# A decoder layer on one core: the first loads of three stages moved into the stage before

**Profile.** The page is one execution under the profiler, slowest core; times in us unless marked ns, Lnnn a source line. Parts: engine busy times, 40 slices in busy tenths (PEclk is TensorE's granted clock), DMA queues, the critical chain, the costliest instruction groups (busy, mean ns, idle before and its releaser), DMA issues. The chain is left out here.

```text
span 1538.1 us, 25151 instructions
## 1 busy us (share of the span) xinstructions
PE 1314.0 (85%) x8380; PEld 985.3 (64%) x8381; DVE 956.6 (62%) x1703; ACT 676.9 (44%) x1237; POOL 542.6 (35%) x460
## 2 busy tenths in 40 slices
PE   3898656759999999739999999869899999999995
PEld 1344356758888888528777778746566666666553
DVE  4899759758999999626666666746411222112296
ACT  2655349937777777622344433321022222222214
POOL 2566500014555555513332333202234444444211
PEclk9999878779999999869999999979999999999998
DMA  3699686643333333032233222141011111111264
GB/s 91 154 236 252 203 229 191 182 142 97 97 97 95 95 95 90 20 96 73 73 100 100 82 63 67 38 147 34 35 51 55 58 55 58 55 58 55 67 193 137
DMA packets 147327, 158.24 MB, mean 103 GB/s; under 512 B 63440, under 2 KB 112176, under 8 KB 145712
## 3 DMA queue, kind: packets, MB, share of 16 engines
q1 hardware_dynamic: 134320, 123.63, 27.6%
q0 software_dynamic: 8320, 29.37, 7.4%
q10 hardware_dynamic: 4608, 4.20, 0.8%
HBM read 104.72 MB, written 42.99 MB: 96 GB/s over the span
## 5 line engine op out<-in xcount | busy, mean ns | idle before, releaser
L2525 DVE TENSOR_TENSOR hidden<-unit_psum,gate 128x352 f32<-128x352 f32 x72 | 37.8, 525 | 210.2 <-ACT gate L2488 210.2
L1938 POOL TENSOR_TENSOR scores<-scores,score_max 128x1024 f32<-128x1024 f32 x32 | 60.7, 1896 | 191.3 <-DVE score_max L1867 191.3
L2456 PE MATMUL unit_psum<-wd,hiddenT 128*128 (+1 forms) x432 | 111.9, 395 | 13.9 <-issue 13.0
L478 PE MATMUL proj_psum<-filtered 128*128 128x512 f32 x192 | 91.7, 623 | 35.0 <-DMA filtered<-in_xT 28.4
L549 PE MATMUL proj_psum<-window,toep 128*128 128x128 f32 x512 | 79.9, 327 | 46.5 <-DMA toep<-in_fir 23.3
L1792 ACT ACTIVATE scoresT<-attend_psum 128x512 f32<-128x512 f32 x64 | 38.0, 597 | 177.8 <-PE attend_psum L1685 177.8
L2387 POOL DMA_INDIRECT unit_rows<-x_rows,token_of_slot x72 | 69.8, 970 | 127.0 <-PE unit_psum L2430 104.5
L668 ACT ACTIVATE filtered<-proj_psum 32x512 f32<-32x512 f32 x168 | 98.6, 587 | 32.1 <-PE proj_psum L549 28.0
L549 PEld LDWEIGHTS proj_psum<-window,toep 128*128 128x128 f32 x512 | 76.3, 239 | 50.1 <-issue 46.2
L2394 POOL DMA_INDIRECT outs<-unit_out,choice_of_slot x72 | 71.1, 987 | 99.5 <-DVE unit_out L2530 96.9
L697 DVE SCALAR_TENSOR_TENSOR filtered<-proj_psum,conv_taps,filtered 128x508 f32<-128x508 f32 (+1 forms) x144 | 95.0, 733 | 14.8 <-ACT filtered L596 14.8
(11 more groups left out here) (285 smaller groups left out, 3197.9 us busy)
## 6 DMA issues: line engine op xcount, KB each, us to landing
toep<-in_fir SPq DMA_DIRECT2D x32, 384.0 KB, 4.0
neg_decay_blocks<-in_gw1s POOLq DMA_DIRECT2D x8, 1280.0 KB, 11.2
ndg<-filtered SPq DMA_DIRECT2D x8, 1024.0 KB, 6.0
neg_decay_gram<-ndg SPq DMA_DIRECT2D x16, 512.0 KB, 3.8
ctxT_tiles<-in_ctxT SPq DMA_DIRECT2D x16, 512.0 KB, 3.6
gathered<-outs SPq DMA_DIRECT2D x32, 256.0 KB, 3.0
window<-value SPq DMA_DIRECT2D x32, 192.0 KB, 3.8
filtered<-in_xT SPq DMA_DIRECT2D x8, 512.0 KB, 6.3
```

The lines of the kernel that those rows point to most:

```text
L478: mm = pe.matmul(psum[:, pair_bank(n, p, m % 2), :], wqkv[m // KD][:, k, (m % KD) * 128:(m % KD) * 128 + 128], xT[:, u, k, :], start=(k == ...
L1938: pool.tensor_tensor(sc[:, i % 2, t, :, :], sc[:, i % 2, t, :, :], wide(mx[:, t, :], [128, XH, L], 2), ALU.subtract).then_inc(shifted[t], 1)
L2456: mm = pe.matmul(psum[:, u, DOWN, 0:D], hidT[0:HR[t], u, t, :], M.wd[0:HR[t], bass.ds(chosen["down"], 1), t, :].rearrange("p e n -> p (e n)"),
```

**Starting point.**

| | us |
|---|---|
| median of 3 executions | 1539.08 (1536.37 to 1542.71) |
| profiled execution | 1539.77 |
| span of the profiled execution (first to last instruction) | 1538.1 |
| busy: PE | 1314.0 (85%) |
| busy: PEld | 985.3 (64%) |
| busy: DVE | 956.6 (62%) |
| busy: ACT | 676.9 (44%) |
| busy: POOL | 542.6 (35%) |

**Computes.**

```python
x = _layernorm(x + _L0_attn_ref(x, ...), axis=-1)
x = _layernorm(x + _L0_xattn_ref(ctx_2048, x, mask_BxS2_fk1, ...), axis=-1)
x = _layernorm(x + _L0_ffn_ref(x, ...), axis=-1)

# first part, per head (4 heads of 64), in blocks of 32 tokens
T = jnp.linalg.inv(jnp.eye(chunk, dtype=q.dtype) - attn)
def step(S, inp):
    q_i, k_i, u0, w_i = inp
    local = jnp.where(incl, q_i @ sw(k_i), 0.0)
    u_i = u0 - w_i @ S
    o_i = q_i @ S + local @ u_i
    return (S + sw(k_i) @ u_i, o_i)
paths = jnp.stack([fir_s(v), fir_m(v), fir_l(v), delta_path, v], axis=3)
logits = gelu(concat([hs, stats(paths)]) @ gW1 + gb1) @ gW2 + gb2
o = einsum('blhp,blhpd->blhd', probs, paths)

# second part: 8 heads of 32
src_trans = (src @ W_src.T + b_src) * src_mask[:, :, None]
tgt_trans = (tgt @ W_tgt.T + b_tgt) * tgt_mask[:, :, None]
src_key, src_val = jnp.split(src_trans, 2, axis=2)
out = concat([tgt, softmax(q @ k.T / sqrt(32)) @ v]) @ W_out.T + b_out

# third part: top 2 of 8 experts, and one shared expert
y = einsum('te,teh->th', cw, eo) + silu(xf @ wg_s) * (xf @ wu_s) @ wd_s
```

**Patch.** All tiles that two stages need at once are put at fixed places in one tensor, `M.arena`, of 128 partitions with 5120 values each, which lives as long as the program. The arena takes over from tensors that belonged to one stage: the filters' `products` and `toep`; mixing's keys, queries, products, inverses and solver blocks; attention's source weights, contexts and masks; routing's first shared tiles and `choice_in_row`; the experts' `unit_rows` and `gathered`. Mixing and attention share one PSUM tensor.

- Filters' tail: after the store of the inverses, SP loads products, keys and queries of the first pair, waits for the store, and loads the first pair's inverses in both layouts, eight small transfers, behind two blanks that POOL now writes there. SP waits for all of it before the stage ends. In mixing, the loads of pair 0 are left out.
- Mixing's drain: SP loads `w_src` and the first two contexts and masks in turn 17, when the last pair's inverses, keys and products have been read. PE makes attention's first keys in turn 18, between the outputs of the last two pairs, into the bank in which attention expects them. In attention these loads and those keys are left out.
- Attention's tail: SP loads the first two shared tiles between the stores of the last units, and waits for them; in routing those two loads are left out.
- Routing's end: POOL waits for the finished `token_of_slot`, issues the first two gathers and waits for them; in the experts' stage those are left out.

```diff
+def context_keys(pe, M, bank, u):
+    tiles, n = context_tiles(M)[0], 2 * L
+    for m in range(KD):
+        for k in range(CTX // 128):
+            mm = pe.matmul(bank[:, m * n:m * n + n], source_weights(M)[:, k, m * 128:m * 128 + 128], tiles[:, u, k, :],
+                           start=(k == 0), stop=(k == CTX // 128 - 1))
+    return mm
...
             sp.dma_start(M.inv_dram.rearrange("b h (c i) j -> (b h) c i j", i=CB), inv[:, :, :, :]).then_inc(inv_stored, 16)
-            sp.wait_ge(inv_stored, 16)
             for u in range(2):
                 sp.wait_ge(qk_stored[u], 32 * (NBLK // 2))
+
+            n = 2 * L
+            sp.dma_start(arena(M, 1024, 2, H * L), M.ndg_dram[0:2].rearrange("b t n -> t b n")).then_inc(mix_in, 16)
+            for at, src in ((2048, M.kT_dram), (2560, M.qT_dram)):
+                sp.dma_start(arena(M, at, KD, n), src[:, 0:n].rearrange("(k p) n -> p k n", p=128)).then_inc(mix_in, 16)
+            sp.wait_ge(inv_stored, 16)
+            for at, blanks in ((0, 1), (3072, 2)):
+                sp.wait_ge(mix_blank, blanks)
+                for c in range(NC):
+                    rows = slice(c * CB, c * CB + CB)
+                    sp.dma_start(arena(M, at, 2, H, L)[rows, :, :, rows].rearrange("t b h c -> t (b h) c"),
+                                 M.inv_dram[0:2, :, rows, :].rearrange("b h t c -> t (b h) c")).then_inc(mix_in, 16)
+            sp.wait_ge(mix_in, 16 * (3 + 2 * NC))
...
+            for g in range(2):
+                pool.wait_ge(inv_row[g], CB - 1)
+            pool.memset(arena(M, 0, 1024), 0.0).then_inc(mix_blank, 1)
+            for w in range(2):
+                pool.wait_ge(half_done[w], NFC)
+            pool.memset(arena(M, 3072, 1024), 0.0).then_inc(mix_blank, 1)
...
             def load_keys(j, u):
+                if is_first(j) and u == 0:
+                    return
...
+            def load_contexts(j, u):
+                if isinstance(j, int) and 2 * j + u == PAIRS - 1:
+                    sp.wait_ge(rows_mm, NC * PAIRS)
+                    sp.dma_start(source_weights(M), M.w_srcT_dram.rearrange("(k p) n -> p k n", p=128)).then_inc(context_in, 16)
+                    sp.wait_ge(cross_mm, PAIRS)
+                    sp.wait_ge(scores_mm, PAIRS)
+                    load_context(sp, M, 0, context_in)
+                    load_context(sp, M, 1, context_in)
+
+            staged_pair_loop(sp, PAIRS, (load_contexts, 2), (load_solver, 1), (load_keys, 1), (load_gate, 1), (load_x, 3),
+                             (load_grams, 0))
+            sp.wait_ge(context_in, 5 * 16)
...
+            def first_keys(j, u):
+                if isinstance(j, int) and 2 * j + u == PAIRS - 1:
+                    pe.wait_ge(context_in, 5 * 16)
+                    pe.wait_ge(row_kept, NC * PAIRS)
+                    context_keys(pe, M, psum[:, SOLVE, :], 0).then_inc(context_mm, 1)
...
-            pool.memset(solver[:, :, :, :, :], 0.0).then_inc(blank, 1)
-            pool.memset(inv[:, :, :, :], 0.0).then_inc(blank, 1)
+            pool.memset(solver[:, 1, :, :, :], 0.0).then_inc(blank, 1)
...
-            sp.dma_start(w_src[:, :, :], part(M.w_srcT_dram, NK)).then_inc(w_src_in, 16)
-            load(0)
             for dst, src in ((w_tgt, part(M.w_tgtT_dram, KD)), (w_out, part(M.w_outT_dram, 2 * KD)),
                              (w_router, part(M.w_routerT_dram, KD))):
...
-            load(1)
             for n in range(2, UNITS + 6):
                 if n < UNITS:
                     load(n)
+                if n == UNITS + 2:
+                    wait_filled(sp, "keys", UNITS - 1)
+                    wait_filled(sp, "values", UNITS - 1)
+                    for u in range(2):
+                        sp.wait_ge(x2T_stored[u], 32)
+                    for i in range(2):
+                        sp.dma_start(early_x2T(M)[:, i, :, :], part(M.x2T_dram[:, BLK * i:BLK * i + BLK], KD)).then_inc(early_in, 16)
...
             def keys(i):
-                u = i % 2
-                pe.wait_ge(loaded[u], 32 * (i // 2 + 1))
+                if i == 0:
+                    return
+                pe.wait_ge(loaded[i % 2], 32 * (i // 2))
...
-            share.load(sp, 0)
             load_down(NE, shared_down_in)
-            share.load(sp, 1)
...
+            pool.wait_ge(tokens_made, 1)
+            for n in range(2):
+                gather_rows(pool, M, n).then_inc(first_rows_in[n], 16)
+            for n in range(2):
+                pool.wait_ge(first_rows_in[n], 16)
```

More of the change, by code:

```diff
@@ L1543, in wait_filled @@
         def wait_filled(eng, what, i):
+            before = 1 if BANK[what] == BANK["keys"] else 0
             if i >= 0:
-                eng.wait_ge(filled[BANK[what]], ahead(what, i) + 1)
+                eng.wait_ge(filled[BANK[what]], ahead(what, i) + 1 - before)
         def wait_emptied(eng, what, i):
@@ L1961, in __init__ @@
         self.M, self.first = M, first
-        self.x2T = sb("x2T", [128, 2, KD, BLK])
+        self.x2T = sb("x2T", [128, 2, KD, BLK]) if held is None else held
+        self.held = 0 if held is None else 1
         self.gate = sb("gate", [128, 2, BLK])
@@ L2037, in route @@
         SETS = 2 * B // SET
-        share = SharedExpert(nc, M, signal, ctx, "early", 0)
+        share = SharedExpert(nc, M, signal, ctx, "early", 0, held=early_x2T(M))
         ones = sb("ones", [128, 128])
@@ L2086, in route @@
         table_mm = signal("table_mm")
+        tokens_made = signal("tokens_made")
+        first_rows_in = [signal(f"first_rows_in{n}") for n in range(2)]
         block = ctx.enter_context(nc.Block())
```

110 lines of the change are left out of this document (65 added, 45 removed).

**Estimate beforehand.** TensorE was taken to fill the stages, so only the seams where it stands still could gain: 0.9 + 5.8 + 5.9 = 12.6 us off the profiled 1539.77 gave 1527.2, with a range of 1522.0 to 1536.0.

**After the run.** Change in run time: -1.3%.

| | before | changed |
|---|---|---|
| first measurement, median us | 1540.70 (4 executions, 1536.37 to 1542.71) | 1520.62 (4, 1519.40 to 1524.34) |
| profiled execution, us | 1539.77 | 1524.34 |
| its span, us | 1538.1 | 1522.6 |

The ratio is 0.9873, 95% interval 0.9838 to 0.9908: faster by about 20 us, 1.3%, where the forecast was 12.6 and the range ended at 1522.0. The two profiled executions lie 15.4 us apart. So by the means the change is worth 14.4 us (standard error 0.9), within 2 us of the forecast.

What follows compares the result with a forecast made beforehand.

Steps and rivals of the forecast that it cites:

- 0.9 + 5.8 + 5.9 = 12.6: Gains in us at mixing's start, at attention's head, and at routing's start and the experts' start together, with their sum.
- Filters to mixing: Small loads end the filters' stage, mixing starts 2.8 us later at 320.5, but TensorE starts at 324.3: gain 0.9.
- Attention's head: Weight loads go out earlier, b_out lands at 679.8, queries start at 680.9 and take 3.69 us: gain 5.8.
- over 4: At attention's head, a sign of a wrong forecast: b_out landing over 4 us after its issue.
- The keys in the drain: Mixing's drain: attention's first keys, at most 7.4 us, fit into TensorE's 10.20 us wait and cost nothing.
- Attention to routing: Routing's first matmul starts 3.8 us earlier, but the counts wait for VectorE, so 1.9 is kept.
- Routing to the experts: GpSimd's gather wait ends routing 0.9 us later than VectorE would; TensorE starts at 1107.5: 5.9 with attention to routing.
- How the numbers follow: Closing step on the whole kernel's time: range 1522.0 to 1536.0, chances 0.75 faster, 0.21 within 0.5%, 0.04 slower.
- the upper bounds: All seams at their best: 1.3 + 7.5 + 6.8 = 15.6 us, giving 1524.2; less 2 us, the range's low end 1522.0.
- The tails absorbed: First rival, stage tails: loads moved ahead lengthen the tail before, leaving a gain of 2.2 us, 1537.6; chance 0.10.
- second rival: Attention's first unit: the clock stays low with the keys gone, costing 6.9 us, giving 1534.1, no change; chance 0.11.
- third rival: Loops of mixing and attention slow from sharing one tensor; 4% on TensorE's turn costs 23 us, 1550.2; chance 0.04.

Runs made afterwards that it cites:

- 22 and 54 executions: All executions of the changed kernel (22, median 1524.2 us, mean 1524.3) and of the kernel before, run beside them (54, median 1538.1, mean 1538.7).
- same: The changed kernel run again with no edit, beside the kernel before: 1524.74 us, ratio 0.9909 to the kernel before.
- same2: The changed kernel run again with no edit, on another chip beside other variants: 1528.37 us, ratio 0.9930 to the kernel before.
- same3: The changed kernel run yet again with no edit: 1522.58 us, ratio 0.9886 to the kernel before.
- gate_late: The changed kernel, with TensorE waiting for the gate weights only where it first uses them: 1520.90 us, ratio 0.9881 to the kernel before.

**Why the prediction was right and wrong.**

**Right: the seams, in place and in size.** Forecast 0.9 + 5.8 + 5.9 = 12.6. By marks in all traces that have a move against all that lack it (runs with a further edit at a seam are left out there): 0.6 to 0.7 at mixing's fifth group, 5.4 from mixing's last transposes to the first scores (23.2 against 28.6), 6.7 from the second scores to the experts' transposes (403.7 against 410.5, by the means), 12.7 to 12.8 in all. Only three traces lack the second move, and three the third and fourth, so each of these is good to about 1 us, and that the parts' errors cancel in the sum is partly luck. By the 22 and 54 executions it is 14.4, with a standard error of 0.9; the difference to the marks is not explained.

- Filters to mixing: that SyncE would end the stage, and mixing's start within 0.2, came as forecast. What failed is that the gain was counted at TensorE's first matmul. At the fifth group it depends on when the clock rises, and the times can't tell it from zero.
- Attention's head: the queries were expected 7.5 after the stage's first issue and came after 7.0, by two errors of opposite sign. The seven issues took 2.9 to b_out's, not 4.3, and b_out landed in 3.1, not 2.1. (That less stood in the queue may be why the issues were shorter; no run tests it.) Even 7.0 was a good draw: in same, same2 and same3 b_out took 4.4, 3.5 and 3.8 and the queries came after 8.25, 7.4 and 7.7; over 4 was named as a sign of being wrong, and same shows it. That the queries would run at the low clock (3.69 forecast, 3.75 measured) was right.
- In the kernel before, b_out had landed (684.9) before the keys were done (687.3), so there the keys set the queries and not the seventh load; only with the contexts early does the load set them.
- The keys in the drain cost nothing, as forecast, but they weren't needed for the gain.
- Attention to routing: the counts came 1.8 earlier relative to the stage's start, forecast 1.9, and attention's own length stayed (319.5 from the second scores, 319.6 before).
- Routing to the experts: GpSimd's wait ended the stage, half a microsecond after VectorE (the next stage's first issue came 1.37 after VectorE's last sum, before 0.81); forecast 0.9.

**Wrong: the low end of the range.** The step that failed is the one in "How the numbers follow": "the upper bounds, less 2 us for the runs' spread". The 2 us were too little. The three executions shown had a spread of 6.3 us; the 22 of the changed kernel lie 13.7 apart, with a standard deviation of 4.0, which gives a median of four a standard error of about 2.5, and the medians of six lie 5.8 apart. The first median lies 6.6 under the 1527.2 of the sum: 3.7 is the draw, 1.8 the gain beyond 12.6, and 1.1 the one profiled execution from which the sum started (1539.77, where the 54 have a mean of 1538.7). So the mechanism stood, and what was mis-sized is the allowance for the draw. I also made the sum without asking which of that execution's groups stood at the low clock: it had the slow logits in mixing's drain and lost 1.6 there, which the first profile of the changed kernel did not.

**Rivals.** The tails absorbed 3.5 at the first seam and about half a microsecond at routing's end, no more. The clock did stay low through the queries, but the transposes and scores behind them took 0.67 and 1.17, before 0.60 and 1.17, in same2 1.06 and 1.38, and the sixteen of keys(1) took 3.62 as before; so 0.7 of the second rival's 6.9 came there, and 1.1 in gate_late, the most in any trace. The loops were not slower, in attention to 0.01 us in 80 and in mixing to 0.04 in 328; no run shows the 4% that the third rival was priced with.

**What to carry to other kernels.**

A wait at the head of an engine's list belongs to the first instruction that needs it: by the traces, moving eleven loads a stage ahead was worth 0.6 to 0.7 us at mixing, and one wait moved behind the first groups about three. Where several loads count into one semaphore, the last sets them all; move the ones that the first steps need to the front with a semaphore of their own. Measure a seam from a mark just ahead of it to one just behind it, in several profiles of each kernel: here the stage ahead alone shifted by more than the first seam is worth, and made 2.2 us of a 2.5 us "gain". Before a sum is made from one profile, look at which groups in drains and heads ran at the low clock, and give the range the spread of executions that this makes.

**What the runs showed of the hardware that was not expected.**

The clock's rise after a stage's start is not fixed by the work: with the same program, the same first groups and the same 0.77 us of waiting before the third, the granted clock was 1.00 by TensorE's third group (same2, 5.1 us after its first matmul) or only by its fifth (same, 9.2 us; 0.50 in the third). In same2:

```profile
325.18 2.88 PE L1124 MATMUL mix_attend_psum<-arena 128*96 128x96 f32 x16 [13.74 <-DMA gate_w_x<-in_gw]
...
330.31 1.05 PE L1144 MATMUL mix_attend_psum<-beta_r_v_to_solution,arena 128*32 128x64 f32 x16 [0.77 <-ACT beta_r_v_to_solution L1266]
```

In both kernels time falls by about 1 us for each 0.001 of mean granted clock. Single executions of one program differ by up to 14 us; in the changed kernel three quarters of the variance lies along that line.
